# The node stage's first product, made in the edge stage and stored as one row per node

## Chip, cores and metric

One core of a Trainium2 chip runs the whole program. The metric is the device time of one execution in microseconds (us), lower is better. The engines are called TensorE (PE in the profile), VectorE (DVE), ScalarE (ACT), GpSimd (POOL) and SyncE (SP, which only issues DMAs here).

## What is computed

A graph network of two layers on 50000 nodes of 256 numbers, with 25000 edges that are sorted by their destination. Every node has a loop to itself in both layers. Cut to what matters:

```python
# layer 1: attention over 8 heads h, edges (src -> dst) and loops
h   = einsum('nf,hfd->hnd', x, W)
e   = leaky_relu(a_s[:, src] + a_d[:, dst], 0.2)      # a_s, a_d: h times att_src, att_dst
alpha = softmax of e over the edges of one dst
agg = sum_h gate[h] * segment_sum(h[src] * alpha, dst)
res = agg + gate @ bias + x
x   = layernorm(x + (gamma * layernorm(res) + beta) @ Wo.T + bo)
# layer 2: normalized sums over the same edges, w from a small network on edge_attr
deg = segment_sum(w, dst) + 1 ;  norm = deg[src]**-.5 * w * deg[dst]**-.5
out = layernorm(x + segment_sum((x @ Wc)[src] * norm, dst) + bc)
```

The kernel uses that the attention weights of one node sum to one. The loop's share then needs no weight of its own: `res` of a node is `x @ M1` plus the bias, where M1 is the gate-weighted sum of the eight head matrices plus the identity, and the edges only add `beta * (x[src] - x[dst]) @ W[h]`, summed over heads and over the node's edges. Most nodes have no edge at all.

## The kernel before

All tables lie in HBM. Nodes and edges are handled in blocks of 512 (four tiles of 128 rows, `TB` = 4): 49 edge blocks (`EB`) and 98 node blocks (`NB`). Each stage is one program block with a barrier behind it, and in each every engine has its own instruction list. The helper `pipeline` writes such a list out: in turn T it emits its steps in the order given, each for block T minus the step's lag. So the order in which one engine comes to its steps is fixed by hand, engines meet only through semaphores, and an instruction that waits holds up everything behind it on its engine. `hold` is the same wait for SP and GpSimd.

The five stages:

1. **Edge stage** (L176 to L393). Per edge block GpSimd gathers the rows `x[src]` and `x[dst]` (eight indirect DMAs, L230), VectorE takes the difference `df` (L316), TensorE transposes `df` and the destination rows (L344, L350), ScalarE evacuates them, SP stores the transposed differences in `diff_t`, and TensorE makes the attention scores (fp32, L364, L366) and the edge network (L355, L370). VectorE applies the leaky relu to the scores. `prepare` (L273) makes the score vectors from W on VectorE once.
2. **Scans** (L433 to L691). Softmax over the edges of each destination as segmented scans on VectorE, over all edges at once. Meanwhile GpSimd builds M1 (`m1`) and the biases out of W and the gates (L522 to L536), and other small matrices.
3. **GAT sums** (L723 to L919). Per edge block: SP loads `diff_t`, ScalarE makes its high part `hi` (L800) and GpSimd the rest `lo` (L766); TensorE multiplies both with the eight heads, four PSUM banks of two heads each, three products per bank and half (L895 to L897); ScalarE takes the first bank into `acc` (`init`, L807), which frees bank 0, VectorE the other three with the edge's weights (`accumulate`, L834); TensorE transposes the sum, VectorE scans along the edges (`scan`, L848), TensorE transposes back (`back`, L916), ScalarE evacuates into `grow` (L816), VectorE makes row means (`means`, L855, L857), GpSimd adds the bias row (`finish`, L787), and SP stores the rows in `gat_tab`, one per edge. GpSimd also scatters each node's last edge number into `last_of` (L776).
4. **Node stage** (L1001 to L1271). Per node block: SP loads `x` and GpSimd gathers for each node the `gat_tab` row of its last edge into `gin` (L1063), which ScalarE has filled with the values of a node that has no edge (`refill`, L1135). Per tile, TensorE transposes `x` (L1093), multiplies it with M1 in split precision (six products, L1104 to L1106), VectorE adds the gathered row (`add_rows`, L1219), TensorE transposes the result (L1115) and multiplies with the output matrix (L1126 to L1128); ScalarE sums the squares (L1164); VectorE splits, adds the residual (L1241) and takes the statistics of the second layernorm (L1246, L1252); ScalarE finishes the rows (L1186), and SP stores them in `x1_tab`.
5. **GCN sums and the last node stage** (L1286 on), which do the second layer.

Split precision means that an fp32 value is multiplied as a rounded high part and a rest, each in one pass.

Of the kernel before, what the change touches and what calls it, by code (L numbers as in the profile page):

```python
# [6 lines left out]
FP32 = mybir.dt.float32  # L7
# [7 lines left out]
P = 128  # L15
# [22 lines left out]
LAST_BASE = N - BLK  # L38

# [39 lines left out]

def build(nc, x, edge_index_cols, edge_dst_cols, edge_next_cols, dst_runs, edge_attr_t,  # L80
# [4 lines left out]
    scores = nc.dram_tensor("scores", (2 * H, EP), FP32).ap()  # L85
    edge_pre = nc.dram_tensor("edge_pre", (1, EP), FP32).ap()
    same_row = nc.dram_tensor("same_row", (K, C), BF16).ap()
    last_of = nc.dram_tensor("last_of", (N, 1), I32).ap()
    gat_tab = nc.dram_tensor("gat_tab", (EP, ROW), FP32).ap()
# [4 lines left out]
    with ctx:  # L94
# [30 lines left out]
        v_diff = sb("v_diff", [P, A, 2 * H])  # L125
        v_dst = sb("v_dst", [P, A, 2 * H])
# [12 lines left out]
        w_hi = sb("w_hi", [P, A, H * D], FP32R)  # L139
        w_lo = sb("w_lo", [P, A, H * D], FP32R)  # L140
        early = ExitStack()
        w_sb = sb("w_sb", [P, A, H * D], stack=early)
        same_p = sb("same_p", [P, C], stack=early)
        same_n = sb("same_n", [P, C], stack=early)
# [6 lines left out]
        s_vload = sem("s_vload")  # L151
# [3 lines left out]
        s_prep = sem("s_prep")  # L155
        s_v = sem("s_v")
        s_gexp_in = sem("s_gexp_in")
# [4 lines left out]
        a_attr = [sem(f"a_attr{s}") for s in range(SL)]  # L162
        a_diff = sem("a_diff")
        a_dps = sem("a_dps")
        a_xps = sem("a_xps")
        a_dsb = sem("a_dsb")
        a_xsb = sem("a_xsb")
        a_zps = sem("a_zps")
        a_tsb = sem("a_tsb")
        a_sps = sem("a_sps")  # L170
        a_wps = sem("a_wps")
        a_ssb = sem("a_ssb")
        a_lrelu = sem("a_lrelu")
        a_dout = [sem(f"a_dout{s}") for s in range(2)]
        a_sout = [sem(f"a_sout{s}") for s in range(2)]
        with ExitStack() as ph:  # L176
            att_bc = sb("att_bc", [P, 2, H * D], stack=ph)
            prod = sb("prod", [P, H * D], stack=ph)
            vtmp = sb("vtmp", [P, 2, A, H], stack=ph)
# [4 lines left out]
            dseg = sb("dseg", [P, C + 2], I32, stack=ph)  # L184
# [5 lines left out]
            x_t = sb("x_t", [P, 2, A, BLK], stack=ph)  # L190
            attr = sb("attr", [3, SL, BLK], stack=ph)
            hid = sb("hid", [P, 2, BLK], stack=ph)
            sc = sb("sc", [2 * H, 2, BLK], stack=ph)
            pre = sb("pre", [1, 2, BLK], stack=ph)
            v_loads = []
            for a in range(A):
                v_loads.append((w_sb[:, a, :].rearrange("p (h d) -> p h d", h=H),
                                W[:, a * P:(a + 1) * P, :].rearrange("h p d -> p h d")))
            v_loads += [
                (att_bc[:, 0, :], att_src.rearrange("h d -> (h d)").partition_broadcast(P)),  # L200
                (att_bc[:, 1, :], att_dst.rearrange("h d -> (h d)").partition_broadcast(P)),
                (gate_bc[:, :], gate_weights.partition_broadcast(P)),
            ]
            for h in range(H):
                v_loads.append((gate_rows[h * K:(h + 1) * K, :], gate_weights[h:h + 1].partition_broadcast(K)))
# [3 lines left out]
            ]  # L209

            with nc.Block() as block:
                @block.gpsimd
                def _(pool):
# [6 lines left out]
                                            base=0, pattern=[[-1, P]], channel_multiplier=1).then_inc(s_const, 1)  # L220
                    hold(pool, s_idx, 16, pool_gate)
# [16 lines left out]
                def _(sp):  # L238
                    sp.dma_start(idx_cols[:, :, :], edge_index_cols.rearrange("p (b c) -> p b c", b=EB)).then_inc(s_idx, 16)
                    for to, of in v_loads:  # L240
                        sp.dma_start(to, of).then_inc(s_vload, 16)
# [3 lines left out]
                    def load_attr(b, s, q):  # L245
                        hold(sp, a_zps, b + 1 - SL, sp_gate)
                        sp.dma_start(attr[:, s, :], edge_attr_t[:, bass.ds(b * BLK, BLK)]).then_inc(a_attr[s], 16)
# [6 lines left out]
                    def store_scores(b, s, q):  # L254
                        hold(sp, a_ssb, b + 1, sp_gate)
                        sp.dma_start(scores[:, bass.ds(b * BLK, BLK)], sc[:, s % 2, :]).then_inc(a_sout[s % 2], 16)
                        sp.dma_start(edge_pre[:, bass.ds(b * BLK, BLK)], pre[:, s % 2, :]).then_inc(a_sout[s % 2], 16)
                    pipeline(sp, EB, SL, SL, [(0, load_attr), (2, store_diff), (4, store_scores)])
                    for s in range(2):
                        hold(sp, a_dout[s], 16 * ((EB + 1 - s) // 2), sp_gate)  # L260
                        hold(sp, a_sout[s], 32 * ((EB + 1 - s) // 2), sp_gate)

                @block.vector
                def _(dve):
# [8 lines left out]
                    def prepare():  # L273
                        dve.wait_ge(s_vload, 16 * len(v_loads))

                        for s in range(2):
                            for a in range(A):
                                link(nc.vector.tensor_tensor(prod[:, :], w_sb[:, a, :], att_bc[:, s, :], ALU.mult))
                                link(nc.vector.reduce_sum(vtmp[:, s, a, :], prod[:, :].rearrange("p (h d) -> p h d", h=H), AX.X))
                        link(nc.vector.memset(v_diff[:, :, :], 0.0))  # L280
# [1331 lines left out]
```

## Time and profile before

| | us |
|---|---|
| median of three runs | 3500.2 (3500.0 to 3507.51) |
| the profiled execution | 3508.7 |
| its span, first to last instruction | 3506.9 |

| engine | busy in the span | share |
|---|---|---|
| TensorE matmul | 3075.1 | 88% |
| VectorE | 2575.8 | 73% |
| GpSimd | 2209.8 | 63% |
| ScalarE | 1726.4 | 49% |

How to read the profile: busy time counts an engine's compute instructions and GpSimd's issues of indirect DMAs. Matmuls overlap, so that the start of one to the start of the next says more of TensorE's pace than the duration of one. A timeline row gives the start, the duration, the engine, the line, the operation with its tiles and shapes, how many instructions were merged, and in brackets how long the engine was idle before and who released it. PEclk is TensorE's granted clock as a share of 2.4 GHz. A DMA queue's row gives packets, megabytes, and the share of the 16 DMA engines' time that its packets took.

### The profile page before, as it was taken

How to read it: one execution, taken by the hardware profiler on the slowest of the kernel's cores; microseconds unless marked ns; L12 is line 12 of the kernel's file. 1: busy time of each engine (PE TensorE's matmuls, PEld its weight loads, DVE VectorE, ACT ScalarE, POOL GpSimd, SP SyncE). 2: the span in 40 equal slices, each digit the busy share in tenths (PEclk: the TensorE clock that was granted, in tenths of full speed). 3: DMA queues.
4: the chain of work that ended last, by engine and by line, in shares of the span. 5: the costliest groups of instructions: out<-in, count | busy, mean ns of one | idle time of the engine just before them, and what ended most of it. 6: DMA issues, size and time to landing. Idle time of an engine off the chain costs nothing. (4 is left out here: it accounts for less than half of the span.)

```text
span 3506.9 us, 68639 instructions
## 1 busy us (share of the span) xinstructions
PE 3075.1 (88%) x16716; PEld 2391.3 (68%) x16716; DVE 2575.8 (73%) x6371; ACT 1726.4 (49%) x3945; POOL 2209.8 (63%) x2174
## 2 busy tenths in 40 slices
PE   4888783499999999999987999999994557999998
PEld 1333331388888888888877999999994554666665
DVE  4332335768777777777777999999994556888887
ACT  1222222122222222222226999999994555777777
POOL 7777775634334433433437888888876776777774
PEclk8988886699999999999998999999996768999999
DMA  5444442011111111111114555555546886776776
GB/s 158 157 156 154 151 157 77 27 35 43 54 53 52 44 54 53 46 51 53 54 41 123 166 162 159 163 167 162 159 137 187 230 231 175 221 217 215 221 218 194
DMA packets 266414, 453.89 MB, mean 129 GB/s; under 512 B 57704, under 2 KB 182602, under 8 KB 265974
## 3 DMA queue, kind: packets, MB, share of 16 engines
q1 hardware_dynamic: 193934, 334.36, 29.2%
q0 software_dynamic: 72128, 118.90, 13.5%
q8 instruction: 20, 0.33, 0.0%
q14 instruction: 36, 0.29, 0.0%
q10 hardware_dynamic: 296, 0.00, 0.0%
HBM read 332.66 MB, written 183.59 MB: 147 GB/s over the span
## 5 line engine op out<-in xcount | busy, mean ns | idle before, releaser
L834 DVE SCALAR_TENSOR_TENSOR acc<-bank,beta_cols_sb,acc 128x256 f32<-128x256 f32 x1176 | 506.1, 477 | 265.9 <-PE bank L897 262.5
L895 PE MATMUL bank<-w_hi,hi 128*128 128x512 f32 x1568 | 614.9, 392 | 15.6 <-POOL lo L766 15.6
L896 PE MATMUL bank<-w_lo,hi 128*128 128x512 f32 x1568 | 610.9, 390 | 0.0
L897 PE MATMUL bank<-w_hi,lo 128*128 128x512 f32 x1568 | 610.8, 390 | 0.0
L1458 POOL DMA_INDIRECT gin_e<-gcn_tab,lidx_e x392 | 402.4, 1027 | 157.1 <-issue 136.1
L766 POOL TENSOR_TENSOR lo<-dt,hi 128x1024 fp32r<-128x1024 f32 x49 | 117.2, 2393 | 593.6 <-ACT hi L800 580.5
L807 ACT ACTIVATE acc<-bank,beta_cols_sb 128x256 f32<-128x256 f32 x392 | 164.8, 474 | 655.6 <-PE bank L897 641.6
L1063 POOL DMA_INDIRECT gin<-gat_tab,lidx x392 | 396.6, 1012 | 108.3 <-issue 101.4
L1479 PE MATMUL bank<-wc,rt_e 128*128 128x256 f32 x1568 | 404.3, 380 | 0.0
L895 PEld LDWEIGHTS bank<-w_hi,hi 128*128 128x128 f32 x1568 | 294.8, 188 | 75.4 <-issue 15.8
L897 PEld LDWEIGHTS bank<-w_hi,lo 128*128 128x128 f32 x1568 | 294.8, 188 | 61.4
L896 PEld LDWEIGHTS bank<-w_lo,hi 128*128 128x128 f32 x1568 | 295.0, 188 | 59.6
L316 DVE TENSOR_TENSOR df<-xs,xd 128x1024 f32<-128x1024 f32 x49 | 60.0, 1224 | 324.6 <-DMA xd<-in_x,idx 324.6
L1479 PEld LDWEIGHTS bank<-wc,rt_e 128*128 128x128 f32 x1568 | 267.9, 191 | 20.5
L1104 PE MATMUL bank<-m_hi,xt_hi 128*128 128x258 f32 x784 | 259.0, 330 | 3.0 <-DVE res L1219 3.0
L1126 PE MATMUL bank<-cwo_hi,rt_hi 128*128 128x256 f32 x784 | 253.5, 323 | 1.0 <-DVE y L1241 1.0
L776 POOL DMA_INDIRECT last_of<-note x196 | 194.1, 990 | 88.3 <-issue 46.7
L1186 ACT ACTIVATE xo<-y,shift,rstd 128x256 f32<-128x256 f32 x392 | 231.2, 593 | 31.4 <-DVE shift L1265 31.3
L230 POOL DMA_INDIRECT xd<-in_x,idx x196 | 207.4, 1058 | 59.7 <-issue 59.4
L230 POOL DMA_INDIRECT xs<-in_x,idx x196 | 201.5, 1028 | 68.5 <-issue 58.2
L1302 POOL DMA_INDIRECT xr<-x_tab,idx_d x196 | 195.8, 999 | 72.5 <-issue 56.1
L1071 POOL TENSOR_TENSOR xb<-xin,out_bias 128x1024 f32<-128x1024 f32 x98 | 235.8, 2406 | 2.1
(228 smaller groups left out, 8022.8 us busy)
## 6 DMA issues: line engine op xcount, KB each, us to landing
x_tab<-xo SPq DMA_DIRECT2D x98, 520.0 KB, 4.6
xin<-in_x SPq DMA_DIRECT2D x98, 512.0 KB
x1in<-x_tab SPq DMA_DIRECT2D x98, 512.0 KB
out_x<-xo_e SPq DMA_DIRECT2D x98, 512.0 KB, 2.8
gat_tab<-grow SPq DMA_DIRECT2D x49, 520.0 KB, 3.7
gcn_tab<-trow SPq DMA_DIRECT2D x49, 520.0 KB
diff_t<-d_t SPq DMA_DIRECT2D x49, 512.0 KB, 3.2
dt<-diff_t SPq DMA_DIRECT2D x49, 512.0 KB, 4.1
```

Source lines behind the costliest of these rows:

```text
L230: nc.gpsimd.indirect_dma_start(out=rows[:, s, t, :], out_offset=None, in_=x[:, :], in_offset=bass.IndirectOffsetOnAxis(ap=idx[:, s, c:c + ...
L834: nc.vector.scalar_tensor_tensor(acc[:, t % 2, h, :], bank[n][:, h * D:(h + 1) * D], beta_cols_sb[:, 2 * n + h, bass.ds(u, 1)], acc[:, t % ...
L895: nc.tensor.matmul(bank[n][:, :], hi[:, s, a, e], w_hi[:, a, w], start=a == 0, stop=False)
L896: nc.tensor.matmul(bank[n][:, :], hi[:, s, a, e], w_lo[:, a, w], start=False, stop=False)
L897: last = nc.tensor.matmul(bank[n][:, :], lo[:, s, a, e], w_hi[:, a, w], start=False, stop=a == A - 1)
L1063: nc.gpsimd.indirect_dma_start(out=gin[:, s, t, :], out_offset=None, in_=gat_tab[:, :], in_offset=bass.IndirectOffsetOnAxis(ap=lidx[:, s, ...
L1071: nc.gpsimd.tensor_tensor(xb[:, s, :, :], xin[:, s, :, :], out_bias[:, :].unsqueeze(1).to_broadcast([P, TB, D]), ALU.add).then_inc(c_xb, 1)
L1104: nc.tensor.matmul(to, xt_hi[:, r % XT, a, :], m1_hi[:, a, :], start=a == 0, stop=False)
L1126: nc.tensor.matmul(to, rt_hi[:, r % RT, a, :], cwo_hi[:, a, :], start=a == 0, stop=False)
L1186: nc.scalar.activation(xo[:, s, t, 0:D], y[:, s, t, :], ACT.Identity, bias=shift[:, s, t:t + 1], scale=rstd2[:, s, t:t + 1]).then_inc(c_fi ...
L1458: nc.gpsimd.indirect_dma_start(out=gin[:, s, t, :], out_offset=None, in_=gcn_tab[:, :], in_offset=bass.IndirectOffsetOnAxis(ap=lidx[:, s, ...
L1479: nc.tensor.matmul(bank[2 + r % 4][:, 0:D], rt[:, r % 4, a, :], wc[:, a, :], start=a == 0, stop=False)
```

## The change

The product of a node's row with M1 no longer stands in the node stage. The edge stage makes it, two node blocks per edge block: SP loads the rows `x` densely, TensorE transposes and multiplies them (four pairs of tiles per turn, threaded between the edge steps), VectorE adds the bias row, ScalarE sums the squares, and SP stores rows of 260 numbers in a new table `node_tab`: the product, its mean, the factor of the second layer (1.0), the sum of squares, and the number of the node's last edge (none).

In the GAT sums, GpSimd fetches the `node_tab` row of every node that an edge block ends (four indirect DMAs), adds the edge sums, writes factor and edge number into it, ScalarE sums its squares anew, and GpSimd scatters the row back (four indirect DMAs). `gat_tab` and `last_of` go.

The node stage loads `node_tab` rows and `x` rows densely and starts with the transpose of the finished rows. Gathers, refills, the transposes and products of `x`, the row add and the squares go, and with them half of its PSUM and most of its tiles; its lags are set anew.

To have M1 early, its sums move from GpSimd in the scans to VectorE ahead of the first edge block; the score vectors are made by TensorE from a transposed W; the score products are made in split precision, so that four score tables of eight rows go to HBM, and the scans add their halves and apply the leaky relu there.

Cut to its core (edge stage on TensorE, then the GAT sums, then the node stage):

```diff
                     def turn(b, s, q):
                         pe.wait_ge(a_diff, b + 1)
-                        wait_reuse(pe, a_dsb, b)
+                        wait_reuse(pe, a_xhi, b)
+                        wait_reuse(pe, a_xlo, b)
                         ...
                         last.then_inc(a_dps, 1)
+                        node_transpose(b, s, q, 0)
+                        ...
+                            node_product(b - 1, 3)
+                        ...
+                        node_transpose(b, s, q, 1)
+                        node_product(b, 0)
+                        pe.wait_ge(a_dsb, b + 1)
                         ...
                         last.then_inc(a_xps, 1)
+                        node_transpose(b, s, q, 2)
+                        node_product(b, 1)
+                        ...
+                        node_transpose(b, s, q, 3)
+                        node_product(b, 2)
                         ...
+                    def node_rows_out(b, s, q, i):
+                        ...
+                            nc.vector.tensor_tensor(nrow[:, slot, 2 * (i % 2) + k, 0:D + 1], bank[6 + k][:, 0:D + 1],
+                                                    bgat[:, :], ALU.add).then_inc(n_row, 1)
...
-                    def note_last(b, s, q):
...
+                    def fetch(b, s, q):
+                        hold(pool, b_rowsum, b - 1, pool_gate)
+                        hold(pool, b_idx, b + 1, pool_gate)
+                        ...
                     def finish(b, s, q):
                         hold(pool, b_evac, b + 1, pool_gate)
                         hold(pool, b_means, b + 1, pool_gate)
...
+                        hold(pool, b_rows[s], 16 * TB * (q + 1), pool_gate)
+                        nc.gpsimd.tensor_tensor(grow[:, s, :, 0:D + 1], grow[:, s, :, 0:D + 1], trows[:, s, :, 0:D + 1],
+                                                ALU.add)
...
+                    def put(b, s, q):
+                        hold(pool, b_sq, TB * (b + 1), pool_gate)
+                        ...
-                    pipeline(pool, EB, 2, 2, [(0, split), (1, note_last), (4, finish)])
+                    pipeline(pool, EB, 2, 2, [(4, finish), (0, split), (3, fetch), (4, put)])
...
-                    pipeline(act, EB, 2, 2, [(0, split), (1, init), (3, evacuate)])
+                    def square(b, s, q):
+                        act.wait_ge(b_rowsum, b + 1)
+                        for t in range(TB):
+                            wait_reuse(act, b_sq, TB * b + t - 1)
+                            nc.scalar.activation(squares[:, t % 2, :], grow[:, s, t, 0:D], ACT.Square,
+                                                 bias=grow[:, s, t, MEAN:MEAN + 1],
+                                                 accum_out=grow[:, s, t, SQ:SQ + 1]).then_inc(b_sq, 1)
+                    pipeline(act, EB, 2, 2, [(0, split), (4, square), (1, init), (3, evacuate)])
...
-                    pipeline(dve, EB, 2, 2, [(4, means), (1, accumulate), (2, scan)])
+                    pipeline(dve, EB, 2, 2, [(4, means), (3, indices), (1, accumulate), (2, scan)])
...
-                    blocks(pool, SL, [(5, put_factor), (3, factor), (0, gather), (2, residual)])
+                    blocks(pool, SL, [(0, residual), (0, put_factor)])
...
-                    pipeline(pe, NT, U, 2, [(0, x_transpose), (RES_LAG, residual), (RT_LAG, res_transpose), (OUT_LAG, project)])
+                    pipeline(pe, NT, U, 2, [(0, pair_transpose), (OUT_LAG + 1, pair_project)])
...
-                    pipeline(act, NT, U, U, [(1, x_evacuate), (RT_LAG + 1, res_evacuate), (RES_LAG + 2, variance),
-                                             (RES_LAG + 4, std), (OUT_LAG + 4, std2), (RES_LAG + 4, refill_used),
-                                             (FIN_LAG, finish)])
+                    pipeline(act, NT, U, U, [(1, res_evacuate), (1, std), (OUT_LAG + 4, std2), (FIN_LAG, finish)])
...
-                    pipeline(dve, NT, U, U, [(IDX_AHEAD + 2, x_low), (IDX_AHEAD + RES_LAG + 1, add_rows),
-                                             (IDX_AHEAD + RT_LAG + 2, res_low), (IDX_AHEAD + OUT_LAG + 1, add_residual),
...
+                    pipeline(dve, NT, U, U, [(0, indices), (2, res_low), (OUT_LAG + 1, add_residual),
+                                             (OUT_LAG + 2, stats2), (OUT_LAG + 3, aggregate2),
+                                             (2, scale), (OUT_LAG + 5, scale2),
+                                             (OUT_LAG + 6, shifts2)])
```

## Rows read from the trace of the kernel before

**Rows 1.** Windows: stretch, length, busy PE PEld DVE ACT POOL, PEclk, DMA, GB/s.

```profile
100.00:300.00 200.00, 162.82 (x532) 63.99 (x532) 61.68 (x96) 51.64 (x95) 153.66 (x153) 0.88 0.49 153
563.00:669.00 106.00, 14.64 (x56) 10.18 (x56) 82.09 (x64) 16.57 (x14) 83.67 (x51) 0.53 0.12 39
676.00:1826.00 1150.00, 1150.00 (x5451) 963.19 (x5451) 879.03 (x1556) 254.44 (x531) 448.21 (x434) 1.00 0.16 48
1849.00:2645.60 796.60, 767.84 (x6272) 744.24 (x6272) 771.21 (x2352) 735.06 (x1866) 658.09 (x690) 0.98 0.50 156
```

**Rows 2.** Timeline of VectorE in one block of the edge stage.

```profile
309.45 1.22 DVE L316 TENSOR_TENSOR df<-xs,xd 128x1024 f32<-128x1024 f32 x1 [7.31 <-DMA xd<-in_x,idx]
```

**Rows 3.** Timeline of TensorE in one block of the edge stage.

```profile
300.16 1.09 PE L344 MATMUL bank<-ident,df 128*128 128x128 f32 x8 [1.48 <-DVE df L316]
301.09 1.04 PE L350 MATMUL bank<-ident,xd 128*128 128x128 f32 x8
302.06 1.12 PE L355 MATMUL bank<-attr,w_sb 3*128 3x512 f32 x2
```

**Rows 4.** DMA queues from 300 to 500 us, edge stage.

```profile
q0 software_dynamic: 7296, 19.93, 34.0%
q1 hardware_dynamic: 3496, 10.74, 14.1%
```

**Rows 5.** Windows behind a gap of TensorE in the edge stage, columns as in the first.

```profile
307.60:310.70 3.10, 0.00 (x0) 0.00 (x0) 1.25 (x3) 0.00 (x0) 2.28 (x3) 0.95 0.28 85
310.70:313.40 2.70, 2.67 (x13) 2.67 (x14) 1.97 (x4) 0.51 (x2) 2.09 (x3) 0.50 0.33 97
```

**Rows 6.** Timelines of TensorE, ScalarE, VectorE in one turn of the GAT sums.

```profile
1003.93 0.48 PE L895 MATMUL bank<-w_hi,hi 128*128 128x512 f32 x1
...
1009.47 0.39 PE L895 MATMUL bank<-w_hi,hi 128*128 128x512 f32 x1
...
1004.36 1.09 ACT L816 ACTIVATE grow<-bank 128x512 f32<-128x512 f32 x2 [5.04 <-PE bank L916]
1005.33 1.06 ACT L800 ACTIVATE hi<-dt 128x1024 fp32r<-128x1024 f32 x1
1006.28 0.84 ACT L807 ACTIVATE acc<-bank,beta_cols_sb 128x256 f32<-128x256 f32 x2
...
1003.92 2.44 DVE L848 TENSOR_TENSOR_SCAN pfx<-mask,pfx,bank 128x512 f32<-128x512 bf16 x2
1006.28 1.19 DVE L855 TENSOR_REDUCE rowsum<-grow 128x4 f32<-128x1024 f32 x1
```

**Rows 7.** Timelines of VectorE and GpSimd at the end of the GAT sums.

```profile
1830.74 0.17 DVE L857 TENSOR_SCALAR grow<-rowsum 128x4 f32<-128x4 f32 x1
...
1831.05 2.36 POOL L787 TENSOR_TENSOR grow<-grow,bgat 128x1028 f32<-128x1028 f32 x1 [20.75 <-issue]
```

**Rows 8.** Timeline of ScalarE in the node stage.

```profile
2299.68 0.50 ACT L1164 ACTIVATE squares<-res 128x256 f32<-128x256 f32 x1
```

**Rows 9.** Timeline of VectorE in the node stage.

```profile
2302.36 0.68 DVE L1225 TENSOR_TENSOR rt_lo<-bank,rt_hi 128x512 fp32r<-128x512 f32 x1
2302.96 0.47 DVE L1241 SCALAR_TENSOR_TENSOR y<-bank,rstd,xb 128x256 f32<-128x256 f32 x1
2303.35 0.41 DVE L1246 BATCH_NORM_STATS2 st<-y 128x6 f32<-128x256 f32 x1
2303.68 0.16 DVE L1252 BATCH_NORM_AGGREGATE mv<-st 128x2 f32<-128x6 f32 x1
2303.77 0.65 DVE L1209 TENSOR_TENSOR xt_lo<-bank,xt_hi 128x512 fp32r<-128x512 f32 x1
...
2307.32 0.80 DVE L1203 COPY lidx<-last_sb 128x4 int32 x1
```

**Rows 10.** DMA queues from 2000 to 2400 us, node stage.

```profile
q1 hardware_dynamic: 14824, 54.39, 41.2%
```

**Rows 11.** DMA totals from 2750 to 2850 us, GCN sums.

```profile
DMA packets 16846, 23.18 MB, mean 232 GB/s; under 512 B 1849, under 2 KB 14405, under 8 KB 16846
```

**Rows 12.** Timeline of VectorE at the start of the scans.

```profile
573.26 2.03 DVE L620 TENSOR_TENSOR work<-s_self,s_edge 126x1792 f32<-126x1792 f32 x1 [7.87 <-DMA s_edge<-scores]
```

More of the change, by code:

```diff
@@ L261, in _ @@
                         hold(sp, a_sout[s], 32 * ((EB + 1 - s) // 2), sp_gate)
+                    for s in range(2):
+                        for half in range(2):
+                            hold(sp, n_out[2 * s + half], 16 * ((EB + 1 - s) // 2), sp_gate)
                 @block.vector
@@ new lines, in first @@
+                    def first(b, s, q):
+                        node_low(b, 0)
+                        if not (isinstance(b, int) and b == 0):
+                            node_rows_out(b - 1, (s - 1) % SL, q - (1 if s == 0 else 0), 3)
+                        node_low(b, 1)
+                        dve.wait_ge(a_dhi, b + 1)
+                        nc.vector.tensor_tensor(d_lo[:, :, :], d_t[:, s % 2, :, :], d_hi[:, :, :].bitcast(FP32), ALU.subtract
+                                                ).then_inc(a_dlo, 1)
+                        node_rows_out(b, s, q, 0)
+                        dve.wait_ge(a_xhi, b + 1)
+                        for a in range(A):
+                            last = nc.vector.tensor_tensor(x_lo[:, a, :], bank[a][:, :], x_hi[:, a, :].bitcast(FP32), ALU.subtract)
+                        last.then_inc(a_xlo, 1)
+                        node_low(b, 2)
+                        node_rows_out(b, s, q, 1)
@@ new lines, in _ @@
+                    pe.wait_ge(s_att_sb, 1)
+                    for g in range(H):
+                        a, h0 = g // (H // 2), 2 * (g % (H // 2))
+                        pe.wait_ge(s_wt_sb, g + 1)
+                        for k in range(2):
+                            at = 2 * (a * H + h0 + k)
+                            for c in range(A):
+                                last = nc.tensor.matmul(bank[3][:, at:at + 2], w_t[:, g, (2 * k + c) * P:(2 * k + c + 1) * P],
+                                                        att_t[:, :, h0 + k, c], start=c == 0, stop=c == A - 1)
@@ new lines, in node_product @@
+                    def node_product(b, i):
+                        u = NP * b + i
+                        pe.wait_ge(n_hi, u + 1)
+                        pe.wait_ge(n_lo, u + 1)
+                        for k in range(2):
+                            wait_reuse(pe, n_row, 2 * u - 1 + k)
+                            to = bank[6 + k][:, 0:D + 2]
+                            for a in range(A):
+                                nc.tensor.matmul(to, xn_hi[:, i % 2, k, a, :], m1_hi[:, a, :], start=a == 0, stop=False)
+                                nc.tensor.matmul(to, xn_hi[:, i % 2, k, a, :], m1_lo[:, a, :], start=False, stop=False)
+                                last = nc.tensor.matmul(to, xn_lo[:, i % 2, k, a, :], m1_hi[:, a, :], start=False, stop=a == A - 1)
+                            last.then_inc(n_ps, 1)
@@ L368, in score @@
                         last.then_inc(a_sps, 1)
-                        pe.wait_ge(a_tsb, b + 1)
-                        nc.tensor.matmul(bank[6][0:1, :], w2_col[:, :], hid[:, s2, :], start=True, stop=True).then_inc(a_wps, 1)
-                    pipeline(pe, EB, SL, SL, [(0, turn), (1, score)])
+                    pipeline(pe, EB, SL, SL, [(0, turn)])
+                    node_product(EB - 1, 3)
                 @block.scalar
@@ L376, in _ @@
                         act.dma_start(to, of).then_inc(s_mlpload, 16)
+                    act.wait_ge(s_att_ps, 1)
+                    nc.scalar.activation(att_t[:, :, :, :], bank[2][:, 0:4 * H].rearrange("p (s h c) -> p s h c", s=2, h=H),
+                                         ACT.Copy).then_inc(s_att_sb, 1)
+                    for g in range(H):
+                        act.wait_ge(s_wt_ps, g + 1)
+                        nc.scalar.activation(w_t[:, g, :], bank[4 + g % 4][:, :], ACT.Copy).then_inc(s_wt_sb, 1)
                     act.wait_ge(s_gexp_in, 1)
@@ L720, in build @@
         b_idx = sem("b_idx")
-        b_noted = [sem(f"b_noted{s}") for s in range(2)]
+        b_rows = [sem(f"b_rows{s}") for s in range(2)]
+        b_sq = sem("b_sq")
         NQ = H // 2
@@ L1442, in store @@
                         sp.dma_start(node_rows(out, b, D, last), xo[:, s, :, :]).then_inc(e_out[s], 16)
-                    blocks(sp, SL, [(0, load), (OUT_BEHIND - 2, store)])
+                    blocks(sp, SL, [(0, load), (E_BEHIND, store)])
                     for s in range(SL):
```

626 lines of the change are left out of this document (340 added, 286 removed).

## The prediction

> **What bounds the kernel now.** I read the busy time by stage first, then in each stage the wait that ends last, the engine timelines of one steady block, and the DMA queues. The kernel is five stages with barriers between them, so a stage can be priced alone [rows 1]: edge stage (about 0 to 563 us), softmax scans (563 to 669), GAT sums (669 to 1849), node stage (1849 to 2646), and two stages after it that the change leaves alone.
> The edge stage runs at the pace of GpSimd's gather issues: 153 GpSimd instructions in 200 us, eight per block, are 19 blocks, 10.5 us each [rows 1]. VectorE sits idle 7.31 us per block until the last gathered row lands [rows 2]. TensorE is busy 163 of 200 us but only because its fp32 work is slow; it also waits.
> The GAT-sum stage is TensorE without a gap: 1150.0 busy of 1150, at clock 1.00, 5451 matmuls, 0.211 us each [rows 1]. A block is 112 of them, 23.5 us.
> The node stage is VectorE: 771 busy of 797, and only fill and drain are missing; TensorE is at 768 [rows 1]. GpSimd's gathers end there before VectorE needs them. So what can pay in the node stage is VectorE work taken out, not the gather as such.
>
> **Node stage (gain).** Gone are, per tile, the x transposes, six products, xt_hi, xt_lo, the row add, the square, and per block four gathers and a refill. VectorE keeps per block of four tiles, by start-to-start intervals [rows 9]: two rt_lo at 0.60, four times y 0.39, statistics 0.33 and aggregation 0.09, some 0.2 of small ones, and one 4-element copy (the ids now, the indices before) that took 0.80 beside GpSimd's big add; alone I would expect it as short as an aggregation, 0.16 [rows 9]. Sum 1.2 + 3.24 + 0.2 + 0.16 to 0.80 = 4.8 to 5.4; I take 5.2 us. TensorE halves to about 3.9 us per block (768/98/2). DMA per block is a 520 KB and a 512 KB load and a 520 KB store, 1.59 MB; at the 330 GB/s of this stage's own queue (54.39 MB in 41.2% of 400 us [rows 10]) that is 4.8 us, just under VectorE. So 98 x 5.2 + 30 fill and drain = 540 against 797: **-257 us**. Bounds: 4.7 us a block (-306), and 6.85 us, if the transfers only got the 232 GB/s of the stage with many 1 KB pieces [rows 11] (-95).
>
> **Edge stage (loss).** The node rows are made here, eight tiles per edge block. TensorE per block: 16 transposes for the edges, 0.93 + 0.97 us [rows 3]; 16 transposes and 48 products for nodes at the node stage's mean of 0.122 us (768/6272 [rows 1]), 7.8; the two fp32 edge-weight products about 1.05 each [rows 3], 2.1; eight 512-column score products at 0.22, 1.75 (they were fp32 before, a saving already in this sum). Together 13.55 us. VectorE sums to 9.9 us (difference 1.22 [rows 2], d_lo, of the same size, the same, four node splits and two x_lo at the 0.60 of rt_lo, eight row adds at the 0.39 of y [rows 9], and a short one), ScalarE to 10.6 (eight squares at 0.50 [rows 8], ten evacuations at half of 1.09, d_hi 1.06 [rows 6]), GpSimd 10.5. Walking one block through the in-order queues, TensorE waits for the row adds twice, 0.3 us or less each; I take **14.1 us** per block. GpSimd is no longer the pace. 49 x (14.1 - 10.5) = +176. The preparation (W transposes, attention vectors, m1 with its split) now stands ahead of block 0 in VectorE's and TensorE's queues; some 60 linked small instructions, +20 (5 to 35). Sum **+196 us**. SP's queue now has two loads and two stores more per block; a store waits for the last square of its half block, and the next block's load is queued behind it, but loads are issued two blocks (over 20 us) ahead, so this is hidden; without that cover a load would cost its landing, some 5 us a block. Bounds for a block: 13.0 (TensorE's sum with every gap closed) and 16.2 (below): +142 to +300.
> DMA there: 3.76 MB a block instead of 1.6. Today's queues hold the engines 34.0% + 14.1% of the time [rows 4], 5.05 us a block; 2.15 MB of dense transfers at 381 GB/s (10.74 MB in 14.1% of 200 us [rows 4]) to 330 [rows 10] add 5.6 to 6.5. So 10.7 to 11.6 us, under 14.1. At the 232 GB/s of rows 11 it would be 16.2.
> The Trainium skill's page "DMA: Bandwidth & Descriptors" (Specifications) puts the HBM limit of one core at about 358 GB/s. The 381 of rows 4 lies above that and rows 11 far below, so it is not what decides here; by it alone a block's transfers would take 10.5 us, an estimate from that page, and the DMA rival below would get no chance at all.
>
> **GAT sums (loss).** The products stay. But ScalarE's order per turn becomes hi split, four **squares of the block three behind the one in the products**, then the four `init` copies that free bank 0 for TensorE. The squares wait for GpSimd's `finish` of the same block, that waits for VectorE's means, and these for VectorE's scan and ScalarE's evacuation at the end of the last turn. Nothing waits on this chain today, because only a store hangs on it. In one turn [rows 6]: TensorE starts its products at 1003.93 and needs bank 0 again at 1009.47; ScalarE's evacuation ends at 1005.45; `init` ran at 1006.28, 0.84 long, in time. With the change: scan ends 1006.36, reduction 1007.47, the means 0.17 when GpSimd is idle [rows 7], 1007.65; GpSimd's add 2.36 with 0.14 to start [rows 7], 1010.15, two small copies 0.3, 1010.45; four squares at 0.50 [rows 8], 1012.45; `init` 0.84, 1013.3. TensorE stands **3.9 us** in each turn, and VectorE's accumulation, also waiting for `init`, starts at 1013.3 but is through before TensorE needs it. In 45 of 49 turns there is a block to square. Behind an idle of 3.1 us in the edge stage TensorE was granted half the clock for 2.7 us [rows 5], which costs about 1.3 us; I add the same here, where until now TensorE never idled and the clock was 1.00 [rows 1]. 45 x 5.2 = 234, and the last row scatters (GpSimd issues of 1.3 us) instead of one store, +8: **+242 us**. Bounds: 3.3 us without clock loss (+157), 6.7 (+310). The new fetches and the scatter are eight GpSimd issues per turn instead of four, in 28 us: hidden.
>
> **Scans (about nothing).** Four VectorE passes of 2.03 us [rows 12] join the scores' halves, +8; two more loads of 784 KB, +4; GpSimd's gate products leave (it is busy 84 of 106 us here, VectorE 82 [rows 1]); VectorE's scans are as long, so this shortens the stage only by some mutual slowing, which I put at 4 us: **+8** (0 to +14).
>
> **Sum.** The profiled execution took 3508.7 us (span 3506.9): 3508.7 - 257 + 196 + 242 + 8 = 3698; it lies 8.5 over the median 3500.2, so in terms of the median about **3690 us**, 5.4% slower.
>
> **Rivals.**
> One, **faster: the squares' chain is hidden.** If the chain from the scan to `init` ends before TensorE needs bank 0 again (5.5 us after its products start), the GAT sums cost only +8 and the total is 3690 - 234 = 3456 (3380 to 3510). For it: all four engines but TensorE have slack in this stage (VectorE 879 of 1150). Against: each link has a row, and they sum to 9.4 us. It decides at 5.5. 12%.
> Two, **slower still: transfers bind.** If both grown stages only get the 232 GB/s of rows 11, the edge stage takes 16.2 us a block (+103) and the node stage 6.85 (+162): 3955. For it: two more 1 MB streams beside the gathers. Against: 4 KB pieces ran at 330 to 381 [rows 4, 10]. 7%.
> Three, **the node stage does not shrink to VectorE's sum**, because its row store must land before GpSimd's factor copy, which stands ahead of the next add of `out_bias`: at 6.2 us a block +98, 3790. 8%, inside the range.
> That the change does what it says, dense reads, is sure from the code; that it pays for itself by this is what the sum denies.
>
> **How the numbers follow.** Forecast 73% for about 3690. The three large terms have ends of -306/-95, +142/+300 and +157/+310; all good ends together give 3493, so even then next to nothing is won; one or two of them off at a time give 3560 to 3830. With rival three inside, the range is **3540 to 3860**, which leaves out rivals one and two. 0.2% is 7 us, about what a measurement of this kernel can tell from no change. Faster by more: 12%, rival one. Within: 2%. Slower: 86%.
>
> **What would show it.** The edge stage should last about 760 us with TensorE nearly gapless and GpSimd waiting; at 16 us a block with DMA share near 1, rival two. In the GAT sums TensorE should idle once a turn with the releaser `init` on ScalarE, a turn of 27 to 29 us and a mean granted clock under 1.00; a turn still at 23.5 is rival one. The node stage should last about 540 us, VectorE near full, TensorE at some 75%; 8 us a block there would prove me wrong on what bounded it. The forecast fails if the chain overlaps in a way the queues' order hides from me, or if a dozen engine handoffs in the edge stage add up to several us a block.

## The result, and the profile after

The changed kernel takes 3763.06 us (median of four, 3758.59 to 3814.12) against 3503.86 (3500.0 to 3508.79): 1.0764 times as long, 95% interval 1.0682 to 1.0846. The profiled execution is the longest of its four, 3814.12 us; the other three lie within 5.3 us of each other (experiment e3 shows where: 46 us of it lie in the node stage).

The stages, in us of the profiled executions. Their bounds are instructions that stand in every trace: the fill of `s_edge` ahead of the scans, VectorE's last product in them, the first transposes of the node stage (so that the GAT sums hold their own drain), and VectorE's first fill of the GCN sums. The two stages behind are alike everywhere (861 to 863 us from the last bound to the end of the span, before and after).

| kernel | edge | scans | GAT sums | node | median, whole |
|---|---|---|---|---|---|
| before | 563.8 | 103.2 | 1185.7 | 793.0 | 3503.9 |
| after | 739.8 | 109.3 | 1524.2 | 577.2 | 3763.1 |
| difference | +176 | +6 | +338.5 | -216 | +259 |

The four differences add up to 305, and 305 is what the two spans differ by (3812.3 and 3506.9). Windows of the changed kernel by stage, columns as in [rows 1]:

```profile
100.00:300.00 200.00, 196.98 (x1326) 152.58 (x1324) 139.09 (x262) 148.52 (x389) 115.50 (x115) 1.00 0.78 270
739.80:849.00 109.20, 14.96 (x56) 10.82 (x56) 80.84 (x64) 14.56 (x13) 26.14 (x16) 0.53 0.15 41
858.00:2320.00 1462.00, 1280.56 (x5457) 1044.08 (x5458) 767.04 (x1604) 349.32 (x899) 607.56 (x558) 0.90 0.16 48
2373.30:2950.50 577.20, 430.51 (x3136) 386.95 (x3136) 554.81 (x1765) 346.18 (x784) 251.93 (x196) 0.96 0.77 269
2400.00:2490.00 90.00, 72.94 (x554) 65.03 (x554) 87.82 (x309) 59.98 (x136) 44.77 (x35) 1.00 0.86 304
2580.00:2670.00 90.00, 62.14 (x439) 56.18 (x440) 88.31 (x250) 47.36 (x109) 34.48 (x28) 0.94 0.70 241
```

The first four lines answer to those of [rows 1]. Edge stage: TensorE from 81% to 98.5% busy, GpSimd from 77% to 58%, so the pace went from GpSimd's issues to TensorE. GAT sums: as many matmuls, but TensorE is no longer gapless (1281 of 1462) and its clock fell from 1.00 to 0.90. Node stage: half the matmuls, VectorE nearly full. Its last two lines are two stretches of 90 us with VectorE equally full and 554 against 439 matmuls: at 32 a block, 5.2 and 6.6 us a block.

Timelines of TensorE in the edge stage of the changed kernel (start, duration, in brackets the idle time before):

```profile
666.40 1.12 PE L552 MATMUL bank<-attr,w_sb 3*128 3x512 f32 x2
671.08 0.39 PE L531 MATMUL bank<-m_hi,xn_hi 128*128 128x258 f32 x1 [0.20 <-DVE nrow L453]
680.30 1.12 PE L552 MATMUL bank<-attr,w_sb 3*128 3x512 f32 x2
```

A block takes 13.90 us, in 38 blocks running, against 10.5 on average before. In it TensorE waits once, 0.20 us, for the row add.

Timelines of one turn of the GAT sums in the changed kernel, which answer to [rows 6]:

```profile
1299.64 0.79 PE L1138 MATMUL bank<-w_hi,hi 128*128 128x512 f32 x1 [4.02 <-ACT acc L1044]
...
1330.30 0.79 PE L1138 MATMUL bank<-w_hi,hi 128*128 128x512 f32 x1 [3.95 <-ACT acc L1044]
...
1320.63 2.45 DVE L1093 TENSOR_TENSOR_SCAN pfx<-mask,pfx,bank 128x512 f32<-128x512 bf16 x2
1322.99 1.20 DVE L1100 TENSOR_REDUCE rowsum<-grow 128x4 f32<-128x1024 f32 x1
...
1324.68 2.39 POOL L1012 TENSOR_TENSOR grow<-grow,trows 128x1028 f32<-128x1028 f32 x1 [15.36 <-DVE grow L1102]
...
1327.45 0.51 ACT L1061 ACTIVATE squares_b<-grow 128x256 f32<-128x256 f32 x1 [4.34 <-POOL grow L1016]
...
1329.43 0.81 ACT L1044 ACTIVATE acc<-bank,beta_cols_sb 128x256 f32<-128x256 f32 x2
```

The chain that was worked out is there link by link: scan, sums, GpSimd's add, four squares (1327.45 to 1329.43), `init`, and TensorE starts at `init`'s end. It waits 46 times, 3.94 us on average. From the end of one wait to the end of the next a turn takes 30.3 us on average (28.8 to 30.8) against 23.53. Of the 6.8 us more, 3.9 are the wait; the rest is the clock, as windows of the turn from 1299.64 us show (columns as above):

```profile
1299.60:1304.90 5.30, 5.26 (x12) 4.13 (x13) 2.87 (x7) 0.84 (x2) 4.08 (x5) 0.50 0.26 66
1304.90:1306.00 1.10, 1.10 (x4) 0.85 (x3) 0.57 (x2) 0.00 (x0) 0.80 (x2) 0.62 0.27 79
1306.00:1326.00 20.00, 20.00 (x98) 16.72 (x96) 12.41 (x25) 3.71 (x7) 4.03 (x4) 1.00 0.10 27
```

Behind this wait TensorE runs over 5 us at half its clock (1.2 GHz, 0.50), 12 matmuls in 5.3 us where 26 go at full clock (98 in 20 us), and loses about 3 us. So it is behind 35 of the 46 waits, with 5.3 to 6.2 us at half clock. Behind the other 11 the low clock lasts only 2.8 to 3.4 us, as behind the wait that ends at 1149.3:

```profile
1149.30:1152.10 2.80, 2.79 (x7) 2.21 (x8) 2.66 (x7) 0.00 (x0) 2.19 (x3) 0.50 0.21 48
1152.10:1155.00 2.90, 2.90 (x14) 2.40 (x13) 1.08 (x3) 0.84 (x2) 2.29 (x3) 0.99 0.33 91
```

Over all waits the clock takes 2.8 us of a turn.

### The profile page after: what moved, and what is told of

Same layout as the page of the kernel before. It is cut to its first block and busy times, and to the rows that moved or that the text cites. A ratio compares the mean times of both kernels' runs of the same rounds, so it can differ in the third digit from the quotient of the medians.

```text
span 3812.3 us, 69909 instructions
## 1 busy us (share of the span) xinstructions
PE 3146.0 (83%) x16813; PEld 2494.4 (65%) x16813; DVE 2552.1 (67%) x6488; ACT 1815.2 (48%) x4341; POOL 1915.9 (50%) x1798
## 5 line engine op out<-in xcount | busy, mean ns | idle before, releaser
L1138 PE MATMUL bank<-w_hi,hi 128*128 128x512 f32 x1568 | 670.5, 428 | 193.6 <-ACT acc L1044 181.4
L1139 PE MATMUL bank<-w_lo,hi 128*128 128x512 f32 x1568 | 657.5, 419 | 0.0
L1140 PE MATMUL bank<-w_hi,lo 128*128 128x512 f32 x1568 | 651.9, 416 | 0.0
L1138 PEld LDWEIGHTS bank<-w_hi,hi 128*128 128x128 f32 x1568 | 323.1, 206 | 282.6 <-ACT acc L1044 200.8
L1012 POOL TENSOR_TENSOR grow<-grow,trows 128x1028 f32<-128x1028 f32 x49 | 117.0, 2388 | 709.0 <-DVE grow L1102 650.6
L1139 PEld LDWEIGHTS bank<-w_lo,hi 128*128 128x128 f32 x1568 | 323.7, 206 | 67.9
L443 DVE TENSOR_TENSOR xn_lo<-bank,xn_hi 128x512 fp32r<-128x512 f32 x196 | 134.0, 684 | 203.3 <-ACT xn_hi L600 203.3
L1303 PEld LDWEIGHTS bank<-cwo_hi,rt_hi 128*128 128x128 f32 x784 | 153.0, 195 | 177.7 <-issue 174.7
L531 PE MATMUL bank<-m_hi,xn_hi 128*128 128x258 f32 x784 | 240.6, 307 | 16.2 <-DVE nrow L453 16.1
L1653 ACT ACTIVATE xo_e<-y_e,shift_e,rstd_e 128x256 f32<-128x256 f32 x392 | 230.3, 590 | 0.5 <-DVE shift_e L1702 0.5
```

The costliest lines, as they stand in the source:

```text
L531: nc.tensor.matmul(to, xn_hi[:, i % 2, k, a, :], m1_hi[:, a, :], start=a == 0, stop=False)
L1138: nc.tensor.matmul(bank[n][:, :], hi[:, s, a, e], w_hi[:, a, w], start=a == 0, stop=False)
L1139: nc.tensor.matmul(bank[n][:, :], hi[:, s, a, e], w_lo[:, a, w], start=False, stop=False)
L1140: last = nc.tensor.matmul(bank[n][:, :], lo[:, s, a, e], w_hi[:, a, w], start=False, stop=a == A - 1)
L1303: nc.tensor.matmul(to, rt_hi[:, r % RT, a, :], cwo_hi[:, a, :], start=a == 0, stop=False)
L1653: nc.scalar.activation(xo[:, s, t, :], y[:, s, t, :], ACT.Identity, bias=shift[:, s, t:t + 1], scale=rstd[:, s, t:t + 1]).then_inc(e_fin, 1)
```

## The experiments

Each is an edit of the changed kernel unless it says otherwise. All stages together, from profiled executions, medians of the whole:

| kernel | edge | scans | GAT sums | node | median, whole |
|---|---|---|---|---|---|
| e1 squares behind `init` | 739.7 | 109.4 | 1353.7 | 530.8 | 3607.4 |
| e2 wait filled | 739.4 | 110.6 | 1412.0 | 540.5 | 3659.8 |
| e3 numbers by GpSimd | 736.2 | 108.6 | 1519.6 | 531.1 | 3759.1 |
| e4 two products of three | 672.3 | 108.4 | 1518.3 | 526.4 | 3691.0 |
| e5 squares in the middle | 740.1 | 109.2 | 1213.3 | 532.5 | 3456.9 |
| e6 e5 and e3 | 739.3 | 109.3 | 1213.5 | 527.4 | 3455.2 |
| e7 e3, a quarter of `x` | 735.5 | 108.2 | 1518.5 | 494.4 | 3725.6 |
| e8 e6, shift by GpSimd | 739.9 | 108.5 | 1213.7 | 987.2 | 3913.6 |
| e9 e8, shift a block earlier | 735.6 | 108.6 | 1213.2 | 542.0 | 3460.0 |

### e1: the squares behind `init`

```diff
-                    pipeline(act, EB, 2, 2, [(0, split), (4, square), (1, init), (3, evacuate)])
+                    pipeline(act, EB, 2, 2, [(0, split), (1, init), (4, square), (3, evacuate)])
```

> One edit to the changed kernel: in the GAT sums ScalarE's squares stand behind the four init copies instead of ahead of them. My theory (the chain scan, means, add, squares, init holds TensorE 4.0 us per turn and the idle halves its clock for some time behind): no wait of TensorE on init, clock 1.00, turn 30.7 to 23.4 us, stage 1511 to about 1190, whole time 3763 to about 3440, below the kernel before. Rival A (the chain is only moved: the row scatter now comes late in the turn, the next number copy of VectorE waits for it and the accumulation behind it too): turn 25 to 28 us, whole time 3520 to 3660. Rival B (the stage is slow because of the eight indirect transfers per turn, not of the order): 3763 as it was.

3607.35 us: 156 us less, about half of what the theory expected, and in rival A's range. The waits on `init` are gone, a turn takes 27.1 us on average (24.4 to 29.5). Timelines of TensorE and VectorE in one turn of e1:

```profile
1304.42 0.50 PE L1138 MATMUL bank<-w_hi,hi 128*128 128x512 f32 x1 [3.70 <-DVE acc L1079]
...
1302.72 0.87 DVE L1118 COPY note<-scatter_to 128x4 int32 x1 [5.31 <-DMA node_tab<-grow,note]
```

The new wait is on VectorE: its copy of the row numbers needs the slot that the scatter of two blocks ago frees, the scatter now follows squares at the end of the turn, and the accumulation that TensorE needs is queued behind the copy.

### e5: the squares in the middle

```diff
                         for t in range(TB):
+                            if t == 2 and not (isinstance(b, int) and b < 3):
+                                square(b - 3, 1 - s, None)
                             act.wait_ge(b_u, TB * NQ * b + NQ * t + 1)
...
-                    pipeline(act, EB, 2, 2, [(0, split), (4, square), (1, init), (3, evacuate)])
+                    pipeline(act, EB, 2, 2, [(0, split), (4, square_rest), (1, init), (3, evacuate)])
```

(`square_rest` does the last three blocks alone.)

> One edit to the changed kernel: ScalarE does the four squares of the block between the second and the third init of a turn, so that init is not late and the row scatter follows some 8 us earlier than with the squares behind all four. With the squares behind them VectorE's copy of the row numbers waited for the scatter (5.3 and 2.6 us in two turns) and TensorE for the accumulation behind it (3.7 and 0.7). Theory (the chain and then the number slot that the scatter frees are all that held TensorE): TensorE without a gap, clock 1.00, turn 23.4 to 23.6 us, GAT sums about 1195 instead of 1524, whole time 3763 to about 3430, under the kernel before. Rival (the eight indirect transfers and GpSimd's add come in the way again at another place): turn 25 us or more, whole time 3510 or more.

3456.90 us, 0.9886 of the kernel before (0.9839 to 0.9932). The turn is 23.53 us in all 39 turns measured, to the hundredth that of the kernel before, with the eight indirect transfers, the wide add and the squares all in it. Windows of e5 over the GAT sums, the second one into their drain (the time behind the last products):

```profile
900.00:2000.00 1100.00, 1100.00 (x5235) 921.84 (x5234) 829.97 (x1542) 336.27 (x881) 604.48 (x554) 1.00 0.21 62
900.00:2100.00 1200.00, 1146.64 (x5545) 963.65 (x5544) 879.79 (x1676) 365.39 (x956) 655.41 (x601) 0.98 0.23 69
```

So the order of one engine's list cost the stage 311 us (1524.2 to 1213.3), and the work that was added cost nothing per turn. What stays, 27.6 us against before, is the drain: from TensorE's last back transposes to the node stage's first it is 43.1 us in the changed kernel (2330.20 to 2373.32), 42.9 in e5, and 19.3 before (1833.43 to 1852.75), and 3.5 more in the wait ahead of them (5.20 against 1.74). The whole is 27 us above the 3430 expected; 18 of them are this drain, for which the expected 1195 had left 9.

### e2: TensorE kept at work through the wait

```diff
+                                if n == 0 and t == 1 and not (isinstance(b, int) and b < 3):
+                                    wait_reuse(pe, b_evac, b - 2)
+                                    for _ in range(18):
+                                        nc.tensor.matmul(bank[6][:, :], hi[:, s, 0, e], w_hi[:, 0, w], start=True, stop=True)
```

> One edit to the changed kernel: where TensorE waits for init in each turn of the GAT sums it runs 18 more products of 512 columns into a bank that nobody reads until it is overwritten (about 3.9 us of work that no output needs). The turn of 30.7 us is 23.4 + 4.0 of wait + 3.3 that I put down to the granted clock behind the wait. Theory (the clock falls because TensorE stood idle): clock 1.00 through the turn, turn about 27.4, stage about 150 us shorter, whole time about 3615 although more work is done. Rival (the clock is lost to something else, the squares or the transfers beside them): the clock stays at half behind the same place, nothing gained, 3763 or up to 90 us more.

3659.82 us, 103 less with more work done. Windows of e2 over the GAT sums:

```profile
900.00:2150.00 1250.00, 1250.00 (x5836) 1034.41 (x5835) 712.27 (x1486) 328.63 (x847) 582.22 (x533) 1.00 0.18 54
```

No gap and clock 1.00. A turn takes 27.86 us instead of 30.3, and the stage 112 us less. The theory holds, but its size was 150: the loss to the clock is 2.8 us a turn on average, not 3.3, and the added products take 0.4 more than the wait did.

### e3: the edge numbers copied by GpSimd

```diff
+                    def ids(b, s, q, last):
+                        hold(pool, c_rows[s], 16 * (q + 1), pool_gate)
+                        nc.gpsimd.tensor_copy(last_sb[:, bass.ds(SL * q + s, 1), :], ...
-                    blocks(pool, SL, [(0, residual), (0, put_factor)])
+                    blocks(pool, SL, [(0, residual), (0, ids), (0, put_factor)])
...
-                    pipeline(dve, NT, U, U, [(0, indices), (2, res_low),
+                    pipeline(dve, NT, U, U, [(2, res_low),
```

> One edit to the changed kernel: the copy of the four edge numbers per node block goes from VectorE to GpSimd, where it stands between the add of the bias and the factor copy. In the profiled execution the copy took 0.13 us in some stretches of the node stage and 1.9 in others (where it falls beside GpSimd's add), and a block took 5.2 or 6.6 us. Theory (VectorE sets the pace and the copy beside the add costs it 1.8 us): every block at 5.0 to 5.2 us, stage 520 to 540 us against 585, and the whole time 3740 to 3760 in each execution, with no long one. Rival (transfers or the store before the factor copy set the pace, and VectorE's copy only fills its wait): stage and time as they were, 3760 to 3815.

3759.07 us (3752.46 to 3761.61), at the upper end of the theory's range: no long execution among four, but hardly less than the ordinary ones of the changed kernel, so that the time alone does not settle it. A block takes 5.3 us, not 5.0 to 5.2. The reason stands in the changed kernel's own trace. Timelines of VectorE and GpSimd in its slow stretch:

```profile
2623.52 1.88 DVE L1356 COPY last_sb<-rin 128x4 int32 x1
...
2622.99 2.39 POOL L1274 TENSOR_TENSOR xb<-xin,out_bias 128x1024 f32<-128x1024 f32 x1 [0.44 <-issue]
```

VectorE's copy of four numbers per row ends at 2625.40, with GpSimd's add (2625.38). So it is with every long one: of the 98 copies of the stage 41 take more than 0.6 us, and each of them ends within 0.1 us of the end of an add. Groups of VectorE's two four-element operations over the whole stage (busy us, mean ns), first the changed kernel:

```profile
L1356 DVE COPY last_sb<-rin 128x4 int32 (+1 forms) x98 | 81.5, 832 | 28.9 <-DMA rin<-node_tab 28.8
L1403 DVE SCALAR_TENSOR_TENSOR shift<-mv,rstd 128x4 f32<-128x4 f32 x98 | 36.6, 373 | 0.0
```

then e3, where the copy is GpSimd's and the shift meets the add instead:

```profile
L1401 DVE SCALAR_TENSOR_TENSOR shift<-mv,rstd 128x4 f32<-128x4 f32 x98 | 66.0, 674 | 0.0
```

Put against the length of the stage:

| kernel | two small operations, us | node stage | difference |
|---|---|---|---|
| after | 118.1 | 577.2 | 459.1 |
| e1 | 71.3 | 530.8 | 459.5 |
| e2 | 80.9 | 540.5 | 459.6 |
| e4 | 67.4 | 526.4 | 459.0 |
| e5 | 73.1 | 532.5 | 459.4 |
| e3 (shift alone) | 66.0 | 531.1 | 465.1 |
| e6 (shift alone) | 62.3 | 527.4 | 465.1 |
| e7 (shift alone) | 30.1 | 494.4 | 464.3 |

In these traces the stage is VectorE's time, and it varies with how these two fall against GpSimd's add. The 46 us by which the changed kernel's profiled stage is longer than e1's are the 47 us of the first column. That the other executions of the changed kernel had the short stage is concluded from their times; they have no trace.

### e7: a quarter of `x` loaded (edit of e3)

```diff
-                        sp.dma_start(xin[:, s, :, :], node_rows(x, b, D, last)).then_inc(c_x[s], 16)
+                        k = TB if isinstance(b, int) and b < SL else 1
+                        sp.dma_start(xin[:, s, 0:k, :], node_rows(x, b, D, last)[:, 0:k, :]).then_inc(c_x[s], 16)
```

> Against the kernel with the edge numbers on GpSimd: in the node stage SP loads a quarter of each block of x behind the first four (128 KB instead of 512), so that the transfers move 1.2 MB per block instead of 1.6 and the residual is of the wrong rows. Theory (VectorE sets the node stage, 98% busy): 531 us as before, whole time 3759. Rival (transfers set it, 299 GB/s being what they can): block 5.3 to about 4.0 us, stage 400 to 450, whole time 3630 to 3680.

3725.61 us, the stage 494.4: neither 531 nor 400 to 450. But 35.9 of the 36.7 us are the shift, 66.0 to 30.1. VectorE is as full as before at 243 GB/s (windows of e7):

```profile
2400.00:2800.00 400.00, 343.58 (x2597) 305.81 (x2595) 392.11 (x1379) 286.11 (x650) 220.25 (x244) 1.00 0.71 243
```

So the transfers, though at 0.83 to 0.88 of the DMA engines' time in e3, don't set the stage. What their being fewer changed is how the shift falls against GpSimd's add; how it does that was not followed further.

### e4: two products of three in the edge stage

```diff
-                                nc.tensor.matmul(to, xn_hi[:, i % 2, k, a, :], m1_lo[:, a, :], start=False, stop=False)
```

> One edit to the changed kernel: the products of a node's high part with the low part of M1 are left out in the edge stage (16 of 48 per block, 1.95 us of TensorE), so that the rows are less exact. Theory (TensorE is the pace of the edge stage, 13.9 us per block at 98% busy): block 12.0 us, stage 95 us shorter, whole time about 3668. Rival (the handoffs between the engines in their fixed order, or the transfers at 272 GB/s, set the pace): block 13 us or more, whole time 3720 to 3763.

3690.99 us, between theory and rival; a block takes 12.54 us, 1.36 less of the 1.95 taken out, and the stage 67.5 less. Timeline of TensorE in e4:

```profile
309.31 0.39 PE L531 MATMUL bank<-m_hi,xn_hi 128*128 128x258 f32 x1 [0.59 <-DVE nrow L453]
```

TensorE is the pace in the changed kernel, but with little room: its wait for VectorE's row add grows from 0.20 to 0.59 us, and the transfers are at 0.88 of the DMA engines' time (100 to 300 us of e4, 0.78 before this edit). Which of the two would bind next was not tried.

### e6, e8 and e9: can both edits be had, and more?

e6 is e5 and e3 together.

> The two edits together: squares between the second and third init, and the edge numbers copied by GpSimd in the node stage. Theory: the stages do not touch, so the GAT sums take about 1195 and the node stage 531, whole time about 3425, 2.3% under the kernel before, with no execution 50 us longer than the others. Rival (the gain of either is given back elsewhere): 3500 or more.

3455.22 us (3450.51 to 3457.41), 0.9867 of the kernel before (0.9847 to 0.9887): the lowest median here. The gain of e5 stays; it is 30 above the 3425 expected, 18 of them by the drain as in e5. Beside e5 the median is only 1.7 us lower, less than either kernel's spread, so a gain from the copy's move is not shown. The four executions spread over 7 us instead of 31.

e8 takes e6 and moves the shift as well:

```diff
-                            nc.vector.scalar_tensor_tensor(shift[:, s, :], mv2[:, s, :, 0], -1.0, rstd2[:, s, :], ...
+                        nc.gpsimd.tensor_tensor(moved[:, s, :], mv2[:, s, :, 0], rstd2[:, s, :], ALU.mult).then_inc(c_moved, 1)
+                        nc.gpsimd.tensor_scalar(shift[:, s, :], moved[:, s, :], -1.0, None, ALU.mult).then_inc(c_shift, 1)
...
+                    blocks(pool, SL, [(0, residual), (0, ids), (4, shifts), (0, put_factor)])
```

> The two edits together, and the four-element shift of the node stage (minus mean times the inverse deviation) also goes from VectorE to GpSimd, as two small operations ahead of the factor copy. In all traces so far the node stage lasted 459 to 465 us plus what VectorE spent in its two four-element operations, the number copy and this one (62 us for the shift alone in the kernel with the two edits, 527 us). Theory (VectorE sets the stage and these operations cost it up to 1.9 us each where they meet GpSimd's add): stage 460 to 475 us, whole time about 3395 to 3405. Rival (the two operations on GpSimd and the waits ahead of them hold the next add up, or the transfers at 300 GB/s bind): stage 520 us or more, whole time 3455 or more.

3913.58 us. Timeline of GpSimd in its node stage:

```profile
2403.36 0.22 POOL L1299 TENSOR_SCALAR shift<-moved 128x4 f32<-128x4 f32 x1 [0.20 <-POOL moved L1297]
2410.54 0.19 POOL L1293 COPY xo<-rin 128x4 f32<-128x4 f32 x1 [6.96 <-DMA x_tab<-xo]
```

The factor copy waits for the store of the very block whose shift was made just ahead of it, so that finish, store and landing stand in GpSimd's list: 10.2 us a block. e9 has `(3, shifts)` in place of `(4, shifts)`.

> As the kernel before it in this series, with GpSimd's shift one block earlier in its order (three blocks behind the add instead of four). With four, GpSimd made the shift of a block directly ahead of the factor copy that waits for the store of the same block: 6.9 us of waiting per block, 10.2 us a block, 987 us the stage. Theory (with a turn between them the store lands in time and VectorE, without its two four-element operations, sets the stage): stage 460 to 475 us, whole time 3395 to 3405. Rival (the loop from shift over finish, store and factor copy to the next shift still binds): 6.5 us a block or more, stage 640 or more, whole time 3560 or more.

3460.01 us, between theory and rival: 5.4 us a block. VectorE's small operations are gone, which leaves it some 464 us of work in 98 blocks, 4.7 us each, but it now waits. Waits of e9 from 2100 to 2500 us (total, times, longest):

```profile
ACT xo L1365 <- POOL shift L1299: 148.1, 74, 4.5
POOL xo L1293 <- DMA x_tab<-xo: 145.0, 73, 4.1
...
DVE rt_lo L1374 <- ACT rt_hi L1344: 49.1, 52, 3.1
```

ScalarE's finish waits for the shift in GpSimd's list, GpSimd's factor copy for the store, and VectorE for a ScalarE that is held up. I read from these waits that the loop from shift over finish and store to the factor copy now sets the block of 5.4 us, where VectorE's work with both small operations took about as long; no run takes this loop apart.

## Why the prediction came out as it did

Forecast 3690, measured 3763, inside 3540 to 3860; slower, as said. By its terms:

- **Edge stage, +196, measured +176.** Mechanism and pace right: TensorE 98.5% busy, 13.90 us a block for the 14.1 forecast. The rest of the miss is the preparation, put at 20: 49 blocks at 3.39 us more are 166, which leaves 10. TensorE's first edge transposes start 11 us later (38.71 for 27.66). The transfers took 0.78 of the DMA engines' time, 10.8 us a block, in the bounds given (10.7 to 11.6).
- **Scans, +8, measured +6.**
- **Node stage, -257.** VectorE bounds it, as forecast. In the traces with its code unchanged and the short stage (e1, e2, e4, e5) it takes 526 to 540 us, -252 to -267. In the profiled execution it was -216. The term that failed is the copy's price, 0.16 to 0.80: it is 0.13 in one stretch and 1.4 to 2.35 in another. The 0.80 of [rows 9] was no upper end but what was left of GpSimd's add when VectorE came to the copy (it ends at 2308.12, the add at 2308.08), as for 90 of the 98 copies of that stage. GpSimd's add before, beside that copy:

```profile
2305.67 2.41 POOL L1071 TENSOR_TENSOR xb<-xin,out_bias 128x1024 f32<-128x1024 f32 x1
```

  The shift, counted among "some 0.2 of small ones", pays in the same way (0.37 us on average, 0.67 in e3). The 6.6 us of the slow stretch lies outside the forecast's 4.7 to 5.4 from VectorE.
- **GAT sums, +242, measured +338.5, above the bound of +310: the step that failed in size.** The wait was right: 3.9 forecast (the rows add up to 3.83) and 3.94 measured, 46 times for 45, which is 6 us in all. The clock loss was put at 1.3 us a turn and is 2.8 on average, which is 71 us. It was carried over from one gap in the edge stage [rows 5], and that gap was among the cheapest of its stage. Between 100 and 560 us the trace before has 17 stretches at half clock: in five of them TensorE works 3.0 to 3.4 us, as behind the gap of [rows 5], in eight 6.8, and in four 9 to 10; the mean is 6.4. Windows of two of the eight, behind waits of 3.15 and 2.95 us:

```profile
249.00:255.70 6.70, 6.70 (x13) 2.00 (x12) 0.65 (x1) 2.82 (x5) 5.17 (x6) 0.50 0.57 182
269.50:276.20 6.70, 6.70 (x17) 2.76 (x16) 1.14 (x2) 2.86 (x5) 4.99 (x5) 0.50 0.57 182
```

  At half clock 6.4 us of work lose 3.2. With the five of 21 gaps of 2.8 us or more behind which the clock did not fall, it is 2.4 a gap. So the stage as a whole gave a price of 2.4 to 3.2 where one gap gave 1.3. Why one stretch is short and another long stays open. The drain was put at +8 for the last scatter and is +27, which is 19 us: GpSimd's adds, fetches and scatters of the last blocks follow one another from 2324 to 2361 us, with no product beside them from 2319 us on. These three make up the 96 us missed.
- **Sum.** Too little by 96 in the GAT sums, too much by 20 in the edge stage and 2 in the scans, and with the node stage of e1 (-262) by 5 there: 3690 + 96 - 27 = 3759 for the 3763 measured.
- **Rivals.** One, the chain hidden: refuted for this order of the list. That another place of the same squares (e5) brings 3456.9, and this rival gave 3456, is chance: e5 has a lower edge stage and a longer drain than the rival had. Two, transfers at 232 GB/s: refuted, 270 in the edge stage, about 300 in the node stage, and e7. Three, the loop from store to factor copy: not the bound in the changed kernel, where VectorE is 98% busy. With the shift in GpSimd's list it is the bound in e8, and by its waits in e9.

## What to carry to other kernels

Before a step that waits on other engines goes into an engine's hand-ordered list, walk the chain that ends in it and find a place where it is already over: here the same four squares cost 311 us ahead of `init` and nothing per turn two `init` copies later, while behind all four they made a new wait through a slot that came free late. Price a wait of TensorE by the clock too, and from all the gaps that a trace has, not from one. And a tiny VectorE operation beside a long GpSimd one is priced by what is left of the long one: if both end together in the trace, its duration there is a wait and can come out longer.

## What the hardware showed that was not expected

- A wait of 3.9 us costs TensorE 6.8 on average: behind it the granted clock is 0.50 for 5.3 to 6.2 us in 35 turns of 46 and for 2.8 to 3.4 in the others. With other matmuls in the gap (e2) it stays at 1.00.
- VectorE's four-element copy takes 0.13 us, or up to 2.35, and in the second case ends with GpSimd's add. The Trainium skill, page "SBUF — State Buffer" (Who interferes with whom), says that where a VectorE and a GpSimd operation both need the port pair that the two engines share, the first holds it for its whole length and the other waits; the trace agrees (the add starts first, at 2622.99, and ends at 2625.38, the copy at 2625.40).
- By this a stage of four engines in step can run in two rhythms, 5.2 and 6.6 us a block, in one execution: the slow one lasted from 2524 to 2755 us, with the fast one on both sides. What makes it change from one to the other was not tried.
